# Audio tower kernel: token scores of a group over four column tiles instead of three

## The chip, the cores and the metric

The kernel runs on one core of a Trainium2 chip. The metric is the device time of one execution in microseconds (us); the time before is the median of three runs.

Engine names are those of the profile: PE is TensorE's matmul, PEld its weight load, DVE is VectorE, ACT is ScalarE, POOL is GpSimd, SP is SyncE. L623 is line 623 of the kernel.

## The reference, cut to what matters

The input x is 128 batches of 64 features by 750 time steps, in f32. Eight steps at a time are pooled into one of 94 tokens, and two further blocks (attention over the 94 tokens, then a gated feed-forward attention) are added to the pooled tokens.

```python
def _L0_tok_ref(x, w, b):                       # k = 8
    pad = -T % k                                # 750 -> 752
    xp = x.reshape(B, F, nw, k).transpose(0, 2, 3, 1)
    scores = jnp.einsum('bwkf,of->bwko', xp, w) + b
    weights = jax.nn.softmax(scores, axis=2)    # over the 8 steps of a token
    return jnp.sum(xp * weights, axis=2)
h = _L0_tok_ref(x, L0_tok_w, L0_tok_b)
h = h + _L0_attn_ref(_layernorm(h), ...)
h = h + _L0_ffn_ref(_layernorm(h), ...)
```

The change touches the first of the three blocks alone.

## The kernel before

**Staging.** The 128 batches are worked on in 32 quads of four. A pair of batches (2 x 64 features) fills the 128 partitions of one slot of `xs`, with 750 of 768 time columns in use: six chunks of 128. Token scores are made for a *group* of four pairs, that is for two quads at once: 16 groups. Each engine runs a hand-written order in `quad(q)`: an iteration g does one step of each stage for quads of different age (scores for g+3 or g+2, pooling for g+2 and g+1, attention for g and g-1, feed-forward for g-2 to g-10), and semaphore waits stand between them. Every second iteration holds a `tok_score` (called the *score iteration* here), the iterations between hold the rest of the token softmax and its turn (the *turn iteration*).

**Token scores.** `tok_score` (L614) multiplies, for each of the four slots and each of its six chunks, a 32-column slice of `tw` (in it the weight stands in two columns, all else is zero) with the chunk. The output has 32 rows, two of which (one for each batch of the pair) are of use; the others add zero. The output rows 32·jj to 32·jj+31 of PSUM bank 2 choose the column tile jj of the array: three tiles, eight products each, 24 in all, 96 rows. An f32 product is recorded as two MATMULs and two LDWEIGHTS.

**Softmax and turn.** `soft_tok` (L1321, DVE) takes the maximum over 8 steps, adds the bias and subtracts, `exp_tok` (L1085, ACT), `norm_tok` (L1331, DVE), then `tok_turn` (L636, PE) turns 96x128 to 128x96 in PSUM and `copy_tok` (L1088, ACT) copies it to `tok_pT`.

**Pooling.** For each quad `turn` (L610, PE) turns twelve chunks of x in three rounds f of four (f = 0 and 1: chunks 0 to 3 of the one or the other pair; f = 2: chunks 4 and 5 of both), each into one PSUM bank, and `scale_x` (L1349, DVE) multiplies a bank of 512 columns by the token weights in `tok_pT` into `xt`: one instruction for each round. `pool_x` (L631, PE) sums.

**Order around the change.** In a score iteration PE does: `score(0)` (L689), `layer2`, `mix3` (L793), `score(1)`, `give_outT` (L707), `tok_score` (L623), `score(2)` (L689), `turn(f=2)` (L610), `mix3` (L789), `give_out` (L716), `score3(0)` (L758 and L763; it waits for `scale_x` f = 2, which frees bank 3, and for the second exponentials), `turn_x` (L675), `turn_p3(5)` (L778), `turn_p3(4)` (L778; it waits for the third exponentials, which free its bank 5), and so on. DVE does `soft_tok` (it waits for `tok_scored`), `least(2)` (L1398), `scale_x` f = 2 (L1349), `guard` (L1438), `add_out`, `stats3`, `soft(0)` (L1427 and L1430; PE's second `score3`, L758, waits for it) without a break of its own. ACT does `exp_s` three times (L1119, 8 ACTIVATEs and 8 reads of the accumulator each); each waits for its `least`.

In a turn iteration `tok_turn` stands between `layer2` and `mix3` on PE, and `copy_tok` on ACT between `copy_cT` (L1124) 1 and 2, ahead of the three `exp_s`.

Of the kernel before, what the change touches and what calls it, by code (L numbers as in the profile page):

```python
# [7 lines left out]
ALU = mybir.AluOpType  # L8
# [4 lines left out]
NBATCH, NFEAT, NTIME = 128, 64, 750  # L13
KW = 8
NTOK = -(-NTIME // KW)
TP = 96
# [18 lines left out]
def bcast(ap, axis, n):  # L35

    ap = ap.unsqueeze(axis)
    shape = list(ap.shape)
    shape[axis] = n
    return ap.broadcast_to(shape)  # L40


def audio_tower(nc, x, tok_w, tok_b, attn_q, attn_k, attn_vo, hl_w, hl_b, wq, wk, wv, gate_w, gate_b,
                ln_g, ln_b, fc1_w, fc1_b, fc2_w, fc2_b, fnorm_g, fnorm_b, fgate_w, out):
    with ExitStack() as ctx:
        def sb(name, shape, dt=F32):
            return ctx.enter_context(nc.sbuf_tensor(name, shape, dt))

        def sem(name):
            return ctx.enter_context(nc.semaphore(name))  # L50


        psum = ctx.enter_context(nc.psum_tensor("psum", [128, 8, 512], F32))
# [3 lines left out]
        ident = ident_w[:, :]  # L57
        neg_half = sb("neg_half", [128, 16])
        eps_c = sb("eps_c", [128, 16])

        tokb = sb("tokb", [TP, 1])

        g_w = sb("g_w", [128, 2, 128])
        vo_w = sb("vo_w", [128, HEADS // 2, NFEAT])
# [12 lines left out]
        tok_loaded = sem("tok_loaded")  # L77
# [8 lines left out]
        NSLOT = 12  # L86
        GQ = GP // 2
        NCH = 6
        tw = sb("tw", [128, 62])
        pick = sb("pick", [128, 2, 32])  # L90
        tok_m = sb("tok_m", [TP, 16])
        tok_mb = sb("tok_mb", [TP, 16])
        tok_e = sb("tok_e", [TP, 16, KW])
        tok_l = sb("tok_l", [TP, 16])
        tok_r = sb("tok_r", [TP, 16])
        tok_pT = sb("tok_pT", [128, 2, TP])
        x_loaded = [sem(f"x_loaded{i}") for i in range(NSLOT)]
        tok_maxed = sem("tok_maxed")
        tok_biased = sem("tok_biased")
# [5 lines left out]
        def tok_S(bank):  # L105
            return psum[:, bank, 0:128]

        def tok_P(bank):
            return psum[:, bank, 0:TP]

        def x_bank(bank):
            return psum[:, bank, :]
# [52 lines left out]
        xs = sb("xs", [128, NSLOT, 128 * NCH])  # L165
        xt = sb("xt", [128, 2, 2, NCH, 2, NFEAT])
# [49 lines left out]
        tok_turned = sem("tok_turned")  # L216
# [9 lines left out]
        x_scaled = sem("x_scaled")  # L226
# [191 lines left out]
        def _(pool):  # L418
# [9 lines left out]

            pool.dma_start(tw[0:NFEAT, 30:31], tok_w.rearrange("o f -> f o")).then_inc(tok_loaded, 16)
            pool.dma_start(tw[NFEAT:128, 31:32], tok_w.rearrange("o f -> f o")).then_inc(tok_loaded, 16)  # L430
            pool.dma_start(tokb[:, :], tok_b.partition_broadcast(TP)).then_inc(tok_loaded, 16)
            pool.affine_select(out=ident, in_=ident, compare_op=ALU.not_equal, fill=1.0,
                               base=0, pattern=[[-1, 128]], channel_multiplier=1).then_inc(pool_own, 1)

# [3 lines left out]
            for par in range(2):  # L438
                k = pick[:, par, 16 * par:16 * par + 16]
# [3 lines left out]
            for par in range(2):  # L443
                k = pick[:, par, 16 * par:16 * par + 16]
# [159 lines left out]
        def _(pe):  # L604
# [8 lines left out]

            def tok_score(n, bank):  # L614

                for p in range(2 * GQ):
                    slot = (2 * n + p) % NSLOT
                    pe.wait_ge(x_loaded[slot], 16 * ((2 * n + p) // NSLOT) + 16)
                    for par in range(2):
                        i = 2 * p + par  # L620
                        for jj in range(3):
                            c = 2 * jj + par
                            mm = pe.matmul(tok_S(bank)[32 * jj:32 * jj + 32, :], tw[:, 30 - 2 * i:62 - 2 * i],  # L623
                                           xs[:, slot, 128 * c:128 * c + 128],
                                           start=(i == 0), stop=(i == 4 * GQ - 1))
                mm.then_inc(tok_scored, 1)

            def pool_x(n, bank):
# [4 lines left out]
                mm.then_inc(x_pooled, 1)  # L633

            def tok_turn(bank):
                pe.transpose(tok_P(bank), tok_e[:, :, :].rearrange("p w k -> p (w k)"), ident[0:TP, 0:TP]).then_inc(tok_turned, 1)  # L636

            def make_g(bank):
                pe.wait_ge(attn_loaded, 16 * 4)
# [180 lines left out]
            def quad(q):  # L820
                for v in range(4):
# [137 lines left out]
                    if exists(g + 2, NQUAD) and (g + 2) % 2 == 0:  # L959
                        pe.wait_ge(tok_normed, ((g + 2) // 2) + 1)  # L960
                        if exists(g - 1, NQUAD):
                            pe.wait_ge(at_cT, 4 * g - 3)
                        elif exists(g, NQUAD):
                            pe.wait_ge(at_q, 4 * g + 2)
                        tok_turn(0)
# [15 lines left out]
                    if exists(g + 3, NQUAD) and (g + 3) % 2 == 0:  # L981
                        tok_score(g + 3, 2)
# [99 lines left out]
        def _(act):  # L1082
# [4 lines left out]
            def copy_tok(n, bank):  # L1087
                act.activation(tok_pT[:, n // GQ % 2, :], tok_P(bank), ACT.Copy).then_inc(tok_ready, 1)  # L1088
# [230 lines left out]
        def _(dve):  # L1319

            def soft_tok(n, bank):  # L1321
                G = n // GQ
                s = tok_S(bank)[0:TP, :].rearrange("p (w k) -> p w k", k=KW)
                dve.tensor_reduce(tok_m[:, :], s, AX.X, ALU.max).then_inc(tok_maxed, 1)
                dve.wait_ge(tok_maxed, G + 1)
                dve.tensor_scalar(tok_mb[:, :], tok_m[:, :], tokb[:, :], None, ALU.add).then_inc(tok_biased, 1)
                dve.wait_ge(tok_biased, G + 1)
                dve.scalar_tensor_tensor(out=tok_e[:, :, :], in0=s, scalar=tokb[:, :], in1=bcast(tok_mb[:, :], 2, KW),
                                         op0=ALU.add, op1=ALU.subtract).then_inc(tok_shifted, 1)
# [8 lines left out]

            def scale_x(n, f, bank):
                Q, pT_ = n % GQ, tok_pT[:, n // GQ % 2, :]  # L1340
                if f < 2:
                    p = 2 * Q + f
                    w = pT_[:, 0:64].rearrange("p (c r) -> p c r", c=2)[:, :, 4 * p:4 * p + 4]
                    out_ = xt[:, n % 2, f, 0:4, :, :]
                    out_ = out_.rearrange("p (c e) two f -> p c (e two) f", c=2)
                else:
                    w = pT_[:, 64 + 8 * Q:72 + 8 * Q].rearrange("p (c r) -> p c r", c=2)
                    out_ = xt[:, n % 2, :, 4:6, :, :].rearrange("p c e two f -> p c (e two) f")
                dve.tensor_tensor(out_, x_bank(bank).rearrange("p (c r f) -> p c r f", c=2, r=4), bcast(w, 3, NFEAT),  # L1349
                                  ALU.mult).then_inc(x_scaled, 1)  # L1350

            def split_w():
                dve.wait_ge(ff_loaded, FF_LOADS)
# [169 lines left out]
            def quad(q):  # L1523
                for v in range(4):
# [15 lines left out]
                    if exists(g + 2, NQUAD) and (g + 2) % 2 == 0:  # L1540
                        dve.wait_ge(tok_scored, ((g + 2) // 2) + 1)
                        soft_tok(g + 2, 2)
# [6 lines left out]
                    if exists(g + 1, NQUAD):  # L1549
                        dve.wait_ge(x_filled, 3 * g + 4)  # L1550
                        dve.wait_ge(tok_ready, ((g + 1) // 2) + 1)
                        scale_x(g + 1, 2, 3)
# [29 lines left out]
                    if exists(g + 1, NQUAD):  # L1582
                        dve.wait_ge(x_filled, 3 * g + 5)
                        scale_x(g + 1, 0, 7)
# [14 lines left out]
                    if exists(g + 1, NQUAD):  # L1599
                        dve.wait_ge(x_filled, 3 * g + 6)  # L1600
                        scale_x(g + 1, 1, 6)
# [98 lines left out]
```

## Time and profile before

| what | value |
|---|---|
| time, median of 3 runs | 991.62 us (989.71, 991.62, 997.84) |
| span of the profiled execution | 992.3 us |
| PE busy | 914.0 us (92%), 16320 MATMULs |
| DVE, ACT, POOL busy | 815.1 (82%), 732.1 (74%), 718.3 us (72%) |
| chain that ended last | PE 74%, ACT 16%, DVE 6% |

The profile is one execution. A matmul's record runs to its modelled end, so records overlap; the spacing of starts tells the pace. In the chain of work that ended last, every stretch of time is given to the one instruction that held up the end. The chain alternates from about 110 us to 850 us: a score iteration and a turn iteration take 55.5 us together.

### The profile page before, as it was taken

Reading aid. Unit: us, or ns where it says so; the run is one execution under the profiler, and the core shown is the slowest. Engines: PE = TensorE matmul, PEld = TensorE weight load, DVE = VectorE, ACT = ScalarE, POOL = GpSimd, SP = SyncE. Lnnn points to the kernel's source line nnn. Section 1 sums busy time; section 2 is a strip of 40 time slices with the busy share of each in tenths; the row PEclk is TensorE's granted clock in tenths of the full one; section 3 lists DMA queues with packets and bytes.
Section 4 is the critical chain, followed back from the end, with each engine's and each line's share of the span. In section 5 each row is a group of like instructions: output and inputs, shape, how many; then the busy total and the mean of one; then the engine's idle time right before and its main releaser. Section 6 shows DMA issues by size and latency. Waiting matters only on the chain.

```text
span 992.3 us, 39594 instructions
## 1 busy us (share of the span) xinstructions
PE 914.0 (92%) x16320; PEld 613.4 (62%) x16320; DVE 815.1 (82%) x1884; ACT 732.1 (74%) x2759; POOL 718.3 (72%) x1055
## 2 busy tenths in 40 slices
PE   4798999999999999999999999999999999999841
PEld 3365666666676666666666666666666666556630
DVE  3446677879898898989898888989899888889877
ACT  0565788887888888878888888878878788885520
POOL 2333234577888787887888787888888788879893
PEclk9777999999999999999999999999999999999975
DMA  7301111110110111111111011111100000000000
GB/s 198 104 7 35 41 41 41 41 41 10 45 42 16 36 44 45 45 44 45 44 45 32 19 43 45 44 45 45 45 13 11 10 12 13 14 13 15 16 8 17
DMA packets 40931, 36.48 MB, mean 37 GB/s; under 512 B 27312, under 2 KB 30512, under 8 KB 40752
## 3 DMA queue, kind: packets, MB, share of 16 engines
q1 hardware_dynamic: 40406, 33.91, 12.3%
q8 instruction: 129, 2.11, 0.9%
q14 instruction: 50, 0.41, 0.1%
q10 hardware_dynamic: 250, 0.05, 0.0%
q0 software_dynamic: 96, 0.00, 0.0%
HBM read 25.08 MB, written 3.08 MB: 28 GB/s over the span
## 4 chain that ended last, share of the span: by engine, by line
PE 74%; ACT 16%; DVE 6%; issue 1%; DMA 1%; POOL 1%; POOLq 0%; DVEq 0%
ACT pu L1119 13%; PE psum L778 10%; PE psum L804 8%; PE psum L699 7%; PE psum L727 6%; PE psum L681 5%; PE psum L689 5%; PE psum L763 5%; PE psum L610 4%; PE psum L623 3%; PE psum L631 3%; PE psum L707 2%; PE psum L797 2%; PE psum L817 2%; PE psum L793 2%; PE psum L813 2%
## 5 line engine op out<-in xcount | busy, mean ns | idle before, releaser
L1119 ACT ACTIVATE pu<-psum,mx 128x94 f32<-128x94 f32 x768 | 247.5, 367 | 15.1 <-DVE mx L1398 14.0
L1119 ACT ACTIVATION_READ_ACCUMULATOR pu<-psum,mx 128x1 f32 x768 | 180.1, 235 | 0.0
L474 POOL TENSOR_TENSOR pu<-pu,pr 128x752 f32<-128x752 f32 x96 | 138.4, 1444 | 34.7 <-DVE pr L1402 34.6
L1398 DVE TENSOR_REDUCE mx<-psum 128x8 f32<-128x752 f32 x96 | 90.0, 938 | 89.2 <-PE psum L689 85.1
L1162 ACT ACTIVATE pT<-psum 96x512 f32<-96x512 f32 (+1 forms) x224 | 131.2, 600 | 35.9 <-PE psum L778 32.2
L508 POOL TENSOR_TENSOR st<-st,neg_half 128x12 f32<-128x12 f32 x64 | 145.9, 2280 | 5.0
L778 PE MATMUL psum<-ident_w,pu 128*96 128x128 f32 (+1 forms) x896 | 134.9, 281 | 13.5 <-ACT pu L1119 7.6
L778 PEld LDWEIGHTS psum<-ident_w,pu 128*96 128x96 f32 (+1 forms) x896 | 101.2, 137 | 41.3 <-issue 17.8
L1427 DVE TENSOR_REDUCE mx<-psum 128x16 f32<-128x1536 f32 (+2 forms) x96 | 116.5, 1213 | 12.1 <-PE psum L763 12.1
L1430 DVE TENSOR_TENSOR pu<-psum,mx 128x1536 f32<-128x1536 f32 (+2 forms) x96 | 117.6, 1225 | 3.3
L804 PEld LDWEIGHTS psum<-gx,ct 128*128 128x128 f32 x768 | 94.0, 193 | 13.0 <-issue 12.8
L804 PE MATMUL psum<-gx,ct 128*128 128x84 f32 x768 | 101.9, 276 | 0.0
L689 PE MATMUL psum<-kp,xT 64*32 64x376 f32 x1536 | 83.4, 491 | 8.0 <-ACT pu L1119 6.0
L1406 DVE STREAM_TRANSPOSE pT<-pu 128x768 f32<-128x768 f32 x96 | 87.7, 942 | 0.0
L727 PE MATMUL psum<-x3T,aq 64*128 64x384 f32 x256 | 78.9, 523 | 0.0
L1124 ACT ACTIVATE cT<-psum 128x384 f32<-128x384 f32 x128 | 53.9, 493 | 33.6 <-PE psum L699 33.6
L1166 ACT ACTIVATE oc<-psum 128x336 f32<-128x336 f32 x96 | 43.0, 447 | 46.8 <-PE psum L804 46.7
L1349 DVE TENSOR_TENSOR xt<-psum,tok_pT 128x512 f32<-128x512 f32 x96 | 64.3, 670 | 15.1 <-PE psum L610 15.1
L699 PE MATMUL psum<-pT,xn 32*64 32x384 f32 x1536 | 70.1, 489 | 0.4 <-ACT kp L1147 0.4
L1112 ACT ACTIVATE kp<-psum 128x384 f32<-128x384 f32 x128 | 59.7, 499 | 14.1 <-PE psum L681 14.1
L763 PE MATMUL psum<-kp,sxT 32*32 32x256 f32 (+2 forms) x3072 | 69.3, 390 | 0.0
L1438 DVE SCALAR_TENSOR_TENSOR ct<-sxT,psum 128x512 f32<-128x512 f32 x96 | 65.4, 681 | 3.5 <-PE psum L797 1.5
(184 smaller groups left out, 2158.6 us busy)
## 6 DMA issues: line engine op xcount, KB each, us to landing
xs<-in_x SPq DMA_DIRECT2D x64, 375.0 KB, 3.7
vb<-va SPq DMA_DIRECT2D x32, 128.0 KB, 2.2
out_h<-ho SPq DMA_DIRECT2D x126, 16.0 KB, 1.4
out_h<-ho SPq DMA_DIRECT2D x126, 7.5 KB, 1.4
vc<-va SPq DMA_DIRECT2D x96, 16.0 KB, 2.3
gx<-in_L_ffn_gate_w SPq DMA_DIRECT2D x16, 0.2 KB
fc<-in_L_ffn_fc_w SPq DMA_DIRECT2D x12, 1.0 KB
fc<-in_L_ffn_fc_b SPq DMA_DIRECT2D x12, 0.1 KB
```

What stands on the lines that cost most here:

```text
L474: pool.tensor_tensor(p, p, bcast(pr[:, j, :, :].rearrange("p a b -> p (a b)"), 2, NTOK), ALU.mult).then_inc(at_normed, 1)
L508: pool.tensor_tensor(st[:, k, 3, :], st[:, k, 2, :], neg_half[:, 0:NJ * NH], ALU.pow).then_inc(rstd, 1)
L689: mm = pe.matmul(psum[TB * b:TB * b + TB, (low, high)[par], 0:HP * NTOK], xT[rows, p, b, TB * j:TB * j + TB], kp[rows, p, b, :, 0:NTOK], s ...
L699: mm = pe.matmul(psum[64 * par:64 * par + 64, banks[b], 0:HP * TP], xn[rows, r, ub, 0, :], pT[rows, :, par, :, ub, :], start=(ub == 0), st ...
L727: return pe.matmul(psum[:, bank, 0:NJ * 128], w[rows], x3T[rows, :, :].rearrange("p b t -> p (b t)"), start=True, stop=True)
L763: mm = pe.matmul(psum[QB * b:QB * b + QB, bank + n, 0:NE * w].rearrange("p (e u) -> p e u", e=NE), sxT[rows, p, j, QB * b:QB * b + QB], kp ...
L778: mm = pe.transpose(psum[0:rows, bank, 128 * e:128 * e + 128], src, ident)
L804: mm = pe.matmul(psum[:, bank, GC * e:GC * e + GC], ct3[:, i, 2 * (e % 2) + e // 2 if i == 1 else e, :], gx[:, e, :], start=True, stop=True)
L1119: ins = act.activation(pu[:, j, par, hp, 0:NTOK], psum[:, (low, high)[par], NTOK * hp:NTOK * hp + NTOK], ACT.Exp, bias=mx[:, j, par, hp:hp ...
L1162: act.activation(pT3[j][:, f - (0, 4, 6)[i], :, :, :].rearrange("p e b t -> p (e b t)"), psum[0:rows, bank, :], ACT.Exp).then_inc(p_copied, 1)
L1427: dve.tensor_reduce(mx3[:, i, :, :], S3(j, bank), AX.X, ALU.max).then_inc(shifted, 1)
L1430: dve.tensor_tensor(p, S3(j, bank), bcast(mx3[:, i, :, :], 3, QB * (j + 1)), ALU.subtract).then_inc(shifted, 1)
```

## The change

The 24 products are dealt over four column tiles with six products each. Chunks 0 to 3 of a slot go to tiles 0 to 3; chunks 4 and 5 of two slots go to tiles 0, 1 and 2, 3 in one round. So the scores stand in 128 rows, and the softmax tensors and the turn grow from 96 rows to 128. The rows of a pair's weights lie in other places of `tok_pT`, and for f = 2 they can no longer be addressed together with both halves of `xt` in one instruction: `scale_x` does f = 2 in two instructions of 256 columns.

```diff
-        tok_pT = sb("tok_pT", [128, 2, TP])
+        tok_pT = sb("tok_pT", [128, 2, 128])
...
             def tok_score(n, bank):
-                for p in range(2 * GQ):
-                    slot = (2 * n + p) % NSLOT
-                    pe.wait_ge(x_loaded[slot], 16 * ((2 * n + p) // NSLOT) + 16)
-                    for par in range(2):
-                        i = 2 * p + par
-                        for jj in range(3):
-                            c = 2 * jj + par
-                            mm = pe.matmul(tok_S(bank)[32 * jj:32 * jj + 32, :], tw[:, 30 - 2 * i:62 - 2 * i],
-                                           xs[:, slot, 128 * c:128 * c + 128],
-                                           start=(i == 0), stop=(i == 4 * GQ - 1))
+                for h in range(GQ):
+                    for p in (2 * h, 2 * h + 1):
+                        slot = (2 * n + p) % NSLOT
+                        pe.wait_ge(x_loaded[slot], 16 * ((2 * n + p) // NSLOT) + 16)
+                        for c in range(4):
+                            pe.matmul(tok_S(bank)[32 * c:32 * c + 32, :], tw[:, 30 - 2 * p:62 - 2 * p],
+                                      xs[:, slot, 128 * c:128 * c + 128], start=(p == 0), stop=False)
+                    i = 2 * GQ + h
+                    for f in range(2):
+                        slot = (2 * n + 2 * h + f) % NSLOT
+                        for e in range(2):
+                            k = 2 * f + e
+                            mm = pe.matmul(tok_S(bank)[32 * k:32 * k + 32, :], tw[:, 30 - 2 * i:62 - 2 * i],
+                                           xs[:, slot, 512 + 128 * e:640 + 128 * e], start=False, stop=(h == GQ - 1))
                 mm.then_inc(tok_scored, 1)
...
             def tok_turn(bank):
-                pe.transpose(tok_P(bank), tok_e[:, :, :].rearrange("p w k -> p (w k)"), ident[0:TP, 0:TP]).then_inc(tok_turned, 1)
+                pe.transpose(tok_P(bank), tok_e[:, :, :].rearrange("p w k -> p (w k)"), ident).then_inc(tok_turned, 1)
...
             def scale_x(n, f, bank):
                 Q, pT_ = n % GQ, tok_pT[:, n // GQ % 2, :]
+                i = 2 * Q + f if f < 2 else 2 * GQ + Q
+                w = pT_.rearrange("p (k r) -> p k r", r=32)[:, :, 2 * i:2 * i + 2]
                 if f < 2:
-                    p = 2 * Q + f
-                    w = pT_[:, 0:64].rearrange("p (c r) -> p c r", c=2)[:, :, 4 * p:4 * p + 4]
-                    out_ = xt[:, n % 2, f, 0:4, :, :]
-                    out_ = out_.rearrange("p (c e) two f -> p c (e two) f", c=2)
+                    dve.tensor_tensor(xt[:, n % 2, f, 0:4, :, :], x_bank(bank).rearrange("p (k two f) -> p k two f", k=4, two=2),
+                                      bcast(w, 3, NFEAT), ALU.mult).then_inc(x_scaled, 1)
                 else:
-                    w = pT_[:, 64 + 8 * Q:72 + 8 * Q].rearrange("p (c r) -> p c r", c=2)
-                    out_ = xt[:, n % 2, :, 4:6, :, :].rearrange("p c e two f -> p c (e two) f")
-                dve.tensor_tensor(out_, x_bank(bank).rearrange("p (c r f) -> p c r f", c=2, r=4), bcast(w, 3, NFEAT),
-                                  ALU.mult).then_inc(x_scaled, 1)
+                    w = pT_.rearrange("p (c e r) -> p c e r", c=2, r=32)[:, :, :, 2 * i:2 * i + 2]
+                    for c in range(2):
+                        ins = dve.tensor_tensor(xt[:, n % 2, c, 4:6, :, :],
+                                                x_bank(bank)[:, 256 * c:256 * c + 256].rearrange("p (e two f) -> p e two f", e=2, two=2),
+                                                bcast(w[:, c, :, :], 3, NFEAT), ALU.mult)
+                    ins.then_inc(x_scaled, 1)
```

Left out of the diff: `tokb`, `tok_m`, `tok_mb`, `tok_e`, `tok_l`, `tok_r` and the view `tok_P` grow from 96 to 128 (rows or columns), and the load of the bias is spread over 128 partitions.

## Rows read from the trace of the kernel before

**Rows 1.** The page, busy time: us (share of the span), instructions of each engine

```profile
PE 914.0 (92%) x16320; PEld 613.4 (62%) x16320; DVE 815.1 (82%) x1884; ACT 732.1 (74%) x2759; POOL 718.3 (72%) x1055
```

**Rows 2.** Chain that ended last, score iteration: start us, us, what held the end

```profile
331.68 1.88 PE psum L623 x48
...
334.94 1.01 PE psum L789 x32
...
338.47 0.66 PE psum L778 x4
...
350.98 0.79 PE psum L631 x16
...
387.22 1.88 PE psum L623 x48
```

**Rows 3.** The same chain, turn iteration

```profile
356.79 0.10 PE psum L636
...
356.91 0.03 ACT tok_pT L1088
...
360.50 5.13 ACT pu L1119 x32
...
365.68 0.66 PE psum L778 x4
```

**Rows 4.** The same chain, the start of the kernel

```profile
10.93 3.66 PE psum L623 x48
...
26.12 0.99 POOL xn L469 x2
...
54.04 5.12 ACT pu L1119 x32
```

**Rows 5.** Timeline of PE, score iteration: start us, us, line, records

```profile
336.45 0.24 PE L758 MATMUL psum<-causB,causA 32*128 32x128 bf16 x4
...
340.92 0.66 PE L610 MATMUL psum<-ident_w,xs 128*128 128x128 f32 x4
341.52 0.23 PE L758 MATMUL psum<-causB,causA 32*128 32x128 bf16 x4
```

**Rows 6.** Timeline of DVE, score iteration; in brackets idle before and its releaser

```profile
333.62 0.29 DVE L1324 TENSOR_REDUCE tok_m<-psum 96x16 f32<-96x128 f32 x1 [0.64 <-PE psum L623]
...
335.63 0.68 DVE L1349 TENSOR_TENSOR xt<-psum,tok_pT 128x512 f32<-128x512 f32 x1
336.23 0.67 DVE L1438 SCALAR_TENSOR_TENSOR ct<-sxT,psum 128x512 f32<-128x512 f32 x1
...
339.71 1.76 DVE L1430 TENSOR_TENSOR pu<-psum,mx 128x1536 f32<-128x1536 f32 x1
```

**Rows 7.** Timeline of ACT, score iteration: third exponentials, their first and last

```profile
335.75 0.34 ACT L1119 ACTIVATE pu<-psum,mx 128x94 f32<-128x94 f32 x1 [1.12 <-DVE mx L1398]
...
338.18 0.23 ACT L1119 ACTIVATION_READ_ACCUMULATOR pu<-psum,mx 128x1 f32 x1
```

**Rows 8.** Instructions of L636 and L610: ns min/median/max, first and last start us

```profile
L636 PE MATMUL psum<-ident_w,tok_e x16: 247/248/421, 16.9 to 800.9; 96*128 96x96 f32 x16
...
L610 PE MATMUL psum<-ident_w,xs x384: 272/273/477, 17.2 to 845.5; 128*128 128x128 f32 x192
```

**Rows 9.** Groups by line and shape: out<-in xcount | busy us, mean ns | idle before

```profile
L1349 DVE TENSOR_TENSOR xt<-psum,tok_pT 128x512 f32<-128x512 f32 x96 | 64.3, 670 | 15.1 <-PE psum L610 15.1
...
L1411 DVE TENSOR_TENSOR hj<-psum,hj 128x192 f32<-128x192 f32 x32 | 11.1, 348 | 0.0
...
L1088 ACT ACTIVATE tok_pT<-psum 128x96 f32<-128x96 f32 x16 | 4.0, 253 | 4.6 <-PE psum L636 4.6
...
L1104 ACT ACTIVATE wtok<-psum 128x128 f32<-128x128 f32 x1 | 0.3, 271 | 0.0
```

**Rows 10.** Busy time by window: PE, PEld, DVE, ACT, POOL, clock, DMA, GB/s

```profile
36.00:47.00 11.00, 8.90 (x55) 4.42 (x55) 6.42 (x14) 7.62 (x42) 6.77 (x8) 0.53 0.48 170
...
57.00:71.00 14.00, 13.12 (x93) 11.41 (x94) 5.34 (x19) 6.04 (x26) 5.64 (x7) 0.63 0.01 1
```

More of the change, by code:

```diff
@@ L59, in audio_tower @@
         eps_c = sb("eps_c", [128, 16])
-        tokb = sb("tokb", [TP, 1])
+        tokb = sb("tokb", [128, 1])
         g_w = sb("g_w", [128, 2, 128])
@@ L90, in audio_tower @@
         pick = sb("pick", [128, 2, 32])
[L91 to L95, printed above, removed]
-        tok_pT = sb("tok_pT", [128, 2, TP])
+        tok_m = sb("tok_m", [128, 16])
+        tok_mb = sb("tok_mb", [128, 16])
+        tok_e = sb("tok_e", [128, 16, KW])
+        tok_l = sb("tok_l", [128, 16])
+        tok_r = sb("tok_r", [128, 16])
+        tok_pT = sb("tok_pT", [128, 2, 128])
         x_loaded = [sem(f"x_loaded{i}") for i in range(NSLOT)]
@@ L108, in tok_P @@
         def tok_P(bank):
-            return psum[:, bank, 0:TP]
+            return psum[:, bank, 0:128]
         def x_bank(bank):
@@ L430, in _ @@
             pool.dma_start(tw[NFEAT:128, 31:32], tok_w.rearrange("o f -> f o")).then_inc(tok_loaded, 16)
-            pool.dma_start(tokb[:, :], tok_b.partition_broadcast(TP)).then_inc(tok_loaded, 16)
+            pool.dma_start(tokb[:, :], tok_b.partition_broadcast(128)).then_inc(tok_loaded, 16)
             pool.affine_select(out=ident, in_=ident, compare_op=ALU.not_equal, fill=1.0,
@@ L1322, in soft_tok @@
                 G = n // GQ
-                s = tok_S(bank)[0:TP, :].rearrange("p (w k) -> p w k", k=KW)
+                s = tok_S(bank).rearrange("p (w k) -> p w k", k=KW)
                 dve.tensor_reduce(tok_m[:, :], s, AX.X, ALU.max).then_inc(tok_maxed, 1)
```

## The prediction

> **What bounds the kernel now.** I read the page's busy times first: PE leads with 92% of the span, and DVE stands at 82% [rows 1], so PE's order is the first suspect, but DVE has little to spare. Then I read the chain that ended last, because it tells in which stretch PE is the limit and in which it isn't. It repeats every 55.54 us (387.22 − 331.68 [rows 2]), one score and one turn iteration, and the two halves have different limits.
>
> In the score iteration the chain runs along PE. The 48 records of a group's scores hold 1.88 us of it [rows 2]. But PE isn't alone. DVE has stood idle for 0.64 us when the scores end, and goes from there without a break of its own into the token softmax, `least(2)`, `scale_x` f = 2 and on to `soft(0)` [rows 6]; ACT has been idle for 1.12 us when `least(2)` releases its third exponentials at 335.75, which end at 338.18 + 0.23 = 338.41, just ahead of PE's L778 at 338.47 [rows 2, 7]. And `soft(0)` ends at 339.71 + 1.76 = 341.47, just ahead of PE's L758 at 341.52 [rows 5, 6]. So three engines start from the end of the scores and meet PE again twice, nearly at the same moment. What the scores give back is what the slowest of the three gives back.
>
> In the turn iteration the chain leaves PE at the turn of the token weights (L636), passes through ACT's copy L1088, and stays on ACT through all exponentials until PE's L778 at 365.68 [rows 3]. What PE saves ahead of that is kept; what is added to L636 or L1088 is paid in full.
>
> At the start the first group's scores hold 3.66 us [rows 4]. The second group's lie beside POOL's layernorm (L469 is on the chain at 26.12), the third's beside ACT's exponentials (on the chain at 54.04) [rows 4].
>
> **The change, part by part.**
>
> *Scores.* 48 records in three tiles are 16 rounds; 48 in four tiles are 12. What does a round cost? L789 puts 32 records of the same 128 columns on four tiles, 8 rounds in 1.01 us; L623 has 16 in 1.88. The difference, 0.87 us over 8 rounds, is 0.109 us for a round whether it holds three tiles or four. L631 has four tiles of 128 rows, as the new scores: 16 records in 0.79 us, 4 rounds of 192 columns [rows 2]. Four rounds fewer: 4 × 0.109 = 0.436 us. For the first group a round costs about 3.66/1.88 of that, 0.21 us, so 0.85 us [rows 2, 4]. The products, weight loads and x loads are the same in number; the last round after the last slot's wait is as long as before, so no load is waited for earlier.
>
> *Softmax.* The instructions are the same in number and columns, with 128 rows in place of 96. From two DVE instructions of 128 partitions, L1349 and L1411 (670 and 348 ns for 512 and 192 columns [rows 9]), a column costs 1.0 ns and the rest of a duration is 0.155 us. For the 128 columns of L1324 that gives 0.283 us; with 96 partitions it takes 0.29 [rows 6]. So rows cost nothing: 0, and no bound from these rows reaches further than 0.01.
>
> *Third multiplication.* The 512-column L1349 lasts 0.68 us, but the next DVE instruction starts 0.60 us after it (335.63 to 336.23 [rows 6]). At 1.0 ns a column 512 are 0.52 us, so 0.08 us of the 0.60 is fixed per instruction and the rest of the 0.155 overlaps the neighbour. The second instruction thus adds about 0.07 to 0.08 us, 0.07 taken. Bounds: 0 below; above, no overlap between the two halves at all: 2 × 0.41 = 0.82 against 0.60, 0.22 us. I take the value next to the lower end because the spacing is measured on this very line. The Trainium skill, VectorE: DVE Perf Modes, section "Side-by-side: where the cycles go for N=2048 bf16", counts about 158 cycles of start and fill for an instruction, 0.165 us at 0.96 GHz. That agrees with the 0.155 us in the durations here, but the spacing shows that half of it is hidden; by that figure of the Trainium skill the sum below would be −3.6 in place of −4.8 us.
>
> In the score iteration this 0.07 us comes back on PE. DVE starts 0.436 us earlier (its idle 0.64 us covers that [rows 6]), and so do `least(2)` and ACT's third exponentials (idle 1.12 us [rows 7]). `scale_x` f = 2 ends only 0.37 us earlier, and PE's first `score3`, which waits for it and starts 0.14 us behind its end (336.31 to 336.45 [rows 5, 6]), can move by hardly more. L778 behind it still waits for ACT, so it moves by the 0.436. But `soft(0)` is 0.37 us earlier, and the second `score3` starts right behind it (341.47, 341.52). On PE itself L758 follows L610 by 0.60 us [rows 5]; it would be ready 0.436 earlier, and now waits 0.07. So a score iteration gains 0.37 us; with bounds 0.436 and 0.22. Thirteen groups lie in the repeating part (16 less the three of the start): 13 × 0.37 = 4.8 us.
>
> In the turn iteration DVE's 0.07 us costs nothing: PE waits for ACT there anyway, up to L778 at 365.68 [rows 3]. If that cover were gone, it would be 13 × 0.07 = 0.9 us.
>
> *Turn and copy.* L636 goes from a 96x96 to a 128x128 matmul: 248 to 273 ns, the median of L610 [rows 8]: +0.025. L1088 goes from 96 to 128 columns: 253 to 271 ns (L1104 [rows 9]): +0.02. Behind them on ACT are the last copy and all 24 exponentials, and nothing absorbs them [rows 3]: 0.045 us, rounded to 0.05, in 14 turns of the loop and about 0.05 at the start: +0.75 us. Bounds per turn 0.02 (the copy alone) and 0.10.
>
> *Sum.* −0.85 − 4.8 + 0.75 = **−4.9 us**. The profiled 992.3 us would become 987.4; against the median of the runs, 991.62 (0.7 us lower), **986.7 us**, −0.5%. With the bounds: best −0.85 − 13 × 0.436 + 0.3 = −6.2; worst −0.85 − 13 × 0.22 + 1.5 = −2.2. So 985.4 to 989.4 for this case.
>
> **The rivals.**
>
> *Another engine takes it back: no change.* For it: DVE already delivers `soft(0)` within 0.05 us of PE's need [rows 5, 6], and DVE gets longer. If DVE's softmax instructions slow down with the fourth quarter of rows, or POOL or ACT sets the period, PE waits at L758 for what it saved. Against: DVE's and ACT's idle of 0.64 and 1.12 us stand just ahead of the released work. Only the start remains, and the turn's price: −0.85 + 0.75 = −0.1, 991.5 us. The Trainium skill, TensorEngine Tiling (Array Packing), section "PSUM Bottleneck", warns of this: packing speeds up TensorE, not what empties PSUM. Here the rows that show it are the idle times; they speak for cover.
>
> *The fourth tile does not run beside the others: slower.* If a round of four splits into two turns of 0.109 us, 24 turns replace 16: +0.87 us in each of 13 groups, +1.7 in the first, +0.75 for the turn: 13.8 us, 1005.4 us. It decides from a round of 1.88/12 = 0.157 us on. Rows of L789 and L631, which have four tiles, speak against it [rows 2]; only there the weights are other than 128 by 32 or the columns other than 128.
>
> *The start's clock shifts, either way.* Between 36 and 71 us the granted clock falls to the lower level (1.2 GHz in place of 2.4) for stretches: means of 0.53 and 0.63 with PE busy 8.90 and 13.12 us [rows 10], after PE had waited for ACT and DVE. One such stretch costs up to 8.90 × 0.47 = 4.2 or 13.12 × 0.37 = 4.9 us. The change moves PE's work by 0.85 us against them, so one more or one fewer can fall: 986.7 ± 4.5, 991.2 or 982.2 us. The three runs, which differ by 8.1 us with the same kernel, speak for such shifts; that no step of the change aims there speaks against.
>
> **How the numbers follow.** Forecast 0.60; taken back 0.18; one low stretch more 0.10, one fewer 0.08; fourth tile in turn 0.04. The range goes from the case with a stretch fewer, 982.2 less the 1.3 us by which the best sum is better, to the case with one more, with the worst sum (2.7 us more): 981.0 to 994.0, rounded; outside are the fourth tile and odd runs. About 1% is what a measurement of this kernel can tell from no change. Faster by over 1% (under 981.7) needs a stretch fewer and the best sum: 0.05. Slower by over 1% (over 1001.5) needs the fourth tile in turn: 0.04. Within 1%: 0.91.
>
> **What would show it.** In the profile of the changed kernel: L623's 48 records hold about 1.44 us of the chain in place of 1.88, with 12 rounds; a larger step means that the fourth tile waits. DVE's idle ahead of L1324 falls from 0.64 to about 0.2 us if DVE's own end was the same. L1349 has 64 instructions of 512 and 64 of 256 columns, the latter about 0.41 us long and starting about 0.34 apart; a spacing of 0.41 would give the upper bound. PE's L758 after the first `soft` starts right behind L1430. L636 has 273 ns, L1088 about 0.27 us. Two scores stand 55.54 − 0.32 = 55.22 us apart; if that stays 55.5, the gain was taken back, and the first idle of PE in the iteration says by whom. It would be wrong if the softmax's DVE instructions got longer with 128 rows, or if the start lasted differently by microseconds.

## The result

| | before | changed |
|---|---|---|
| time, median of 6 runs each | 992.68 us (989.71 to 997.84) | 986.92 us (985.44 to 990.96) |
| ratio, 95% interval | | 0.9954 [0.9934, 0.9974] |
| span of the profiled execution | 992.3 us | 984.0 us |
| two scores in the loop, start to start | 55.54 us | 55.07 us |

The kernel is faster by 0.5%, and the forecast was 986.7 us. In the loop it got there with one term other than forecast, and that is what the experiments are about; the start of the kernel differs too, which is told with the sum.

The chain of work that ended last, of the changed kernel (start us, us, what held the end), over one score and one turn iteration, answers to [rows 2, 3]. L621 and L628 are the new scores, L640 the turn, L1092 the copy; L762, L782 and L1123 are the lines that were L758, L778 and L1119.

```profile
327.78 0.57 PE psum L621 x16
328.35 0.22 PE psum L628 x8
328.57 0.44 PE psum L621 x16
329.01 0.22 PE psum L628 x8
...
337.12 0.23 PE psum L762 x4
...
352.38 0.12 PE psum L640
...
352.52 0.03 ACT tok_pT L1092
...
382.85 0.57 PE psum L621 x16
```

The 48 records hold 0.57 + 0.22 + 0.44 + 0.22 = 1.45 us in place of 1.88. From the scores to the turn there are now 352.38 − 327.78 = 24.60 us where there were 25.11 [rows 2, 3]: 0.51 gained. From the turn to the next scores there are 382.85 − 352.38 = 30.47 in place of 30.43: 0.04 paid. So the loop gains 0.47 us each time, not the 0.32 of the forecast, and all of the surplus is in the score iteration: 0.51 us there is more than the 0.37 forecast, and more than the 0.436 that stood as its upper bound. PE's timeline says where it comes from, first before, then changed (it counts each record from its own start, the chain from the end of the one ahead):

```profile
335.88 0.56 PE L716 MATMUL psum<-ident_w,oT 64*64 64x64 f32 x12
...
337.86 1.26 PE L778 MATMUL psum<-ident_w,pu 128*128 128x128 f32 x8
338.96 1.02 PE L804 MATMUL psum<-gx,ct 128*128 128x84 f32 x8
```

```profile
331.55 0.56 PE L720 MATMUL psum<-ident_w,oT 64*64 64x64 f32 x12
332.05 0.23 PE L762 MATMUL psum<-causB,causA 32*128 32x128 bf16 x4
...
333.45 1.20 PE L782 MATMUL psum<-ident_w,pu 128*128 128x128 f32 x8
334.49 0.57 PE L808 MATMUL psum<-gx,ct 128*128 128x84 f32 x4
...
336.45 0.66 PE L610 MATMUL psum<-ident_w,xs 128*128 128x128 f32 x4
```

- PE's first `score3` no longer waits for `scale_x`. It starts 332.05 − 331.55 = 0.50 us behind L720; before, it started 336.45 − 335.88 = 0.57 behind L716 [rows 5].
- `turn_p3(5)` and `turn_p3(4)` (L782) still wait for ACT's third exponentials, but less: 334.49 − 333.45 = 1.04 us in place of 338.96 − 337.86 = 1.10. Without a wait the eight records take 0.89 (the run without the bias addition, below).
- PE's second `score3` now waits for DVE: it starts 337.12 − 336.45 = 0.67 us behind L610, in place of 0.60 [rows 5].

With the scores that is 0.43 + 0.07 + 0.06 − 0.07, about the 0.51. Of these three changes only the last was forecast. The other two waits shrink because DVE's chain gains more than PE's 0.43 us: `soft(0)` ends 337.06 − 327.78 = 9.28 us after the scores begin, in place of 341.47 − 331.68 = 9.79 (rows below and [rows 6]).

DVE's timeline of the changed kernel, the same stretch (in brackets idle time before and its releaser), answers to [rows 6]:

```profile
329.30 0.29 DVE L1328 TENSOR_REDUCE tok_m<-psum 128x16 f32<-128x128 f32 x1 [0.22 <-PE psum L628]
329.62 0.38 DVE L1330 TENSOR_SCALAR tok_mb<-tok_m,tokb 128x16 f32<-128x16 f32 x1
...
331.15 0.75 DVE L1353 TENSOR_TENSOR xt<-psum,tok_pT 128x256 f32<-128x256 f32 x2
331.81 0.68 DVE L1444 SCALAR_TENSOR_TENSOR ct<-sxT,psum 128x512 f32<-128x512 f32 x1
...
335.30 1.76 DVE L1436 TENSOR_TENSOR pu<-psum,mx 128x1536 f32<-128x1536 f32 x1
```

The idle time has fallen from 0.64 to 0.22 us, the two halves of the third multiplication take 331.81 − 331.15 = 0.66 us of DVE in place of 0.60, and `soft(0)` ends at 337.06, just ahead of PE's L762 at 337.12. All this was forecast. What wasn't: the addition of the bias to the maximum, `tok_mb`, takes 0.38 us. The same instruction in the kernel before, on DVE's timeline there:

```profile
333.94 0.54 DVE L1326 TENSOR_SCALAR tok_mb<-tok_m,tokb 96x16 f32<-96x16 f32 x1
```

It is an instruction of 16 columns, and at the start of the kernel it takes 0.23 us. The timelines of POOL, first before, then changed, have the answer:

```profile
333.95 0.97 POOL L469 TENSOR_TENSOR xn<-xc,ln_rs 128x192 f32<-128x192 f32 x2
```

```profile
329.46 0.51 POOL L465 TENSOR_TENSOR xc<-hj,ln_mv 128x192 f32<-128x192 f32 x1
```

Before, `tok_mb` ended at 333.94 + 0.54 = 334.48; POOL's first L469 (two in 0.97 us) began with it, at 333.95, and took about 0.5 us, to 334.45. Changed, it ends at 330.00, and POOL's L465 at 329.46 + 0.51 = 329.97. Both times it ends 0.03 us behind the instruction that POOL was running. Since the scores end 0.44 us earlier in POOL's round, `tok_mb` meets the rest of L465 and not the whole of an L469, and is 0.16 us shorter. So far that is an idea from two timelines; the runs below test it.

One group of the loop is a test of its own. In the sixth, at about 220 us, POOL stands elsewhere beside DVE, and `tok_mb` takes 0.23 us in the kernel before and 0.53 in the changed one. From its scores to the next the chain has 276.14 − 220.79 = 55.35 us before, 0.19 less than in the later groups, and 272.70 − 217.48 = 55.22 changed, 0.15 more: where the addition doesn't get shorter, the distance is the one forecast. In the two runs without the addition (below) the same distance is that of the later groups, 55.36 and 54.98 us.

### The profile page after: what moved, and what is told of

Read it like the earlier page. It is cut to its first block, busy times and chain, and to the rows that moved or that the text cites. A ratio compares the mean times of both kernels' runs of the same rounds, so it can differ in the third digit from the quotient of the medians.

```text
span 984.0 us, 39626 instructions
## 1 busy us (share of the span) xinstructions
PE 903.5 (92%) x16320; PEld 604.0 (61%) x16320; DVE 815.4 (83%) x1916; ACT 732.6 (74%) x2759; POOL 719.0 (73%) x1055
## 4 chain that ended last, share of the span: by engine, by line
PE 75%; ACT 16%; DVE 6%; issue 1%; DMA 1%; POOL 1%; POOLq 0%; DVEq 0%
ACT pu L1123 14%; PE psum L782 10%; PE psum L808 9%; PE psum L703 7%; PE psum L731 6%; PE psum L693 5%; PE psum L685 5%; PE psum L767 5%; PE psum L610 4%; PE psum L635 3%; PE psum L711 3%; PE psum L801 2%; PE psum L821 2%; PE psum L797 2%; PE psum L817 2%; PE psum L621 2%
## 5 line engine op out<-in xcount | busy, mean ns | idle before, releaser
L1123 ACT ACTIVATE pu<-psum,mx 128x94 f32<-128x94 f32 x768 | 248.2, 370 | 8.0 <-DVE mx L1404 6.7
L1123 ACT ACTIVATION_READ_ACCUMULATOR pu<-psum,mx 128x1 f32 x768 | 182.2, 238 | 0.0
L1166 ACT ACTIVATE pT<-psum 96x512 f32<-96x512 f32 (+1 forms) x224 | 131.1, 601 | 34.1 <-PE psum L782 29.9
L782 PE MATMUL psum<-ident_w,pu 128*96 128x128 f32 (+1 forms) x896 | 132.1, 277 | 13.2 <-ACT pu L1123 7.4
L782 PEld LDWEIGHTS psum<-ident_w,pu 128*96 128x96 f32 (+1 forms) x896 | 99.5, 135 | 39.8 <-issue 17.2
L525 POOL TENSOR_TENSOR ft<-ft,fx 128x192 f32<-128x192 f32 x29 | 17.2, 592 | 70.0 <-DVE ft L1512 70.0
```

The source lines that it names most:

```text
L782: mm = pe.transpose(psum[0:rows, bank, 128 * e:128 * e + 128], src, ident)
L1123: ins = act.activation(pu[:, j, par, hp, 0:NTOK], psum[:, (low, high)[par], NTOK * hp:NTOK * hp + NTOK], ACT.Exp, bias=mx[:, j, par, hp:hp ...
L1166: act.activation(pT3[j][:, f - (0, 4, 6)[i], :, :, :].rearrange("p e b t -> p (e b t)"), psum[0:rows, bank, :], ACT.Exp).then_inc(p_copied, 1)
```

## The experiments

Every run's profile gives the distance between two scores, start to start in the chain, which agrees within 0.02 us from the seventh group on (about 275 us; the ones ahead of it differ). The totals of two runs can differ by more than the effects looked for (last section). So the small effects are read from the distance.

### The bias addition reads PSUM (kernel before)

```diff
-                dve.tensor_reduce(tok_m[:, :], s, AX.X, ALU.max).then_inc(tok_maxed, 1)
+                m = psum[0:96, bank, 128:144]
+                dve.tensor_reduce(m, s, AX.X, ALU.max).then_inc(tok_maxed, 1)
...
-                dve.tensor_scalar(tok_mb[:, :], tok_m[:, :], tokb[:, :], None, ALU.add).then_inc(tok_biased, 1)
+                dve.tensor_scalar(tok_mb[:, :], m, tokb[:, :], None, ALU.add).then_inc(tok_biased, 1)
```

> The kernel before, with the token maximum put into PSUM, so that the bias addition that reads it (tok_mb) reads PSUM and not SBUF. Theory (that addition waits for POOL's running instruction, and DVE's chain holds the score iteration): the addition takes about 0.23 us in every group in place of 0.54, DVE is 0.31 us earlier, PE's L758 and L778 stop waiting for DVE and ACT (0.07 + 0.17 us), and two scores stand 55.30 us apart in place of 55.54. Rival A (the addition is long for another reason): it stays at 0.54 us and the distance at 55.54. Rival B (PE alone holds the score iteration): the addition gets shorter and the distance stays 55.54 us.

The instruction (ns min/median/max, first and last start us), and the chain:

```profile
L1327 DVE TENSOR_SCALAR tok_mb<-psum,tokb x16: 229/230/232, 15.6 to 775.5; 96x16 f32<-96x16 f32 x16
```

```profile
330.27 1.88 PE psum L623 x48
...
338.50 0.04 issue
338.53 0.86 PE psum L797 x53
...
385.63 1.88 PE psum L623 x48
```

All 16 take 0.23 us now; in the kernel before the row of the same line has a median of 539 ns. The work and the columns are the same, only the maximum lies elsewhere, so the time above 0.23 us was a wait that this operand in SBUF brings. Rival A falls. The distance is 55.36 us, 0.18 less than before, so the wait did hold the score iteration; Rival B falls too. I expected 0.24. The chain shows the rest: PE now waits at L797 for ACT's copy of `pT` (L1162; the "issue" of 0.04), and ACT's copies had waited 0.30 us for PE's L778. This round from PE over ACT to PE stood right behind the wait that was removed.

### No bias addition at all (kernel before)

```diff
-                dve.tensor_scalar(tok_mb[:, :], tok_m[:, :], tokb[:, :], None, ALU.add).then_inc(tok_biased, 1)
-                dve.wait_ge(tok_biased, G + 1)
-                dve.scalar_tensor_tensor(out=tok_e[:, :, :], in0=s, scalar=tokb[:, :], in1=bcast(tok_mb[:, :], 2, KW),
-                                         op0=ALU.add, op1=ALU.subtract).then_inc(tok_shifted, 1)
+                dve.tensor_tensor(tok_e[:, :, :], s, bcast(tok_m[:, :], 2, KW), ALU.subtract).then_inc(tok_shifted, 1)
```

> The kernel before without the bias addition: the maximum is subtracted from the raw scores (the bias cancels in the softmax). Theory: DVE's chain is 0.58 us shorter, PE is the limit from there, so no more than in before_max_psum: 55.30 us between two scores. Rival B (PE alone): 55.54. A rival in which DVE alone holds the score iteration: 54.96 us.

```profile
328.63 1.88 PE psum L623 x48
...
336.35 0.50 ACT pT L1162
336.85 0.04 issue
336.89 0.86 PE psum L797 x53
...
383.98 1.88 PE psum L623 x48
```

55.35 us, no less than in the run above. Of the time that DVE saves further, 0.23 us go into a new wait ahead of `least(2)` for PE's `score(2)` (L689). So the score iteration of the kernel before lost 0.18 us to DVE's chain, and behind it the limit is PE with ACT's copies of `pT`, which the chain now runs through.

### Twelve rounds on three tiles (kernel before, a fourth of the products left out)

```diff
-                    for par in range(2):
+                    for par in range(2) if p < 3 else ():
...
-                                           start=(i == 0), stop=(i == 4 * GQ - 1))
+                                           start=(i == 0), stop=(i == 5))
```

> The kernel before, three tiles, with the products of a group's fourth pair left out: 12 rounds in place of 16; one instruction for the third multiplication, 96 rows. Theory: DVE starts 0.436 us earlier and the bias addition takes 0.38 in place of 0.54 us by the new phase to POOL: 54.95 us between two scores (55.10 if the addition keeps 0.54). Rival (the fourth tile gives something of its own): 55.3 us or more.

```profile
328.74 1.44 PE psum L623 x36
...
383.73 1.44 PE psum L623 x36
```

54.99 us, 0.55 less, and `tok_mb` took 0.39 to 0.41 us in these groups. Twelve rounds on three tiles hold 1.44 us and twelve on four tiles 1.45: a round costs the same with a fourth tile, and the tile gives nothing beyond the four rounds that it saves.

### The third multiplication in two instructions (kernel before)

```diff
-                dve.tensor_tensor(out_, x_bank(bank).rearrange("p (c r f) -> p c r f", c=2, r=4), bcast(w, 3, NFEAT),
-                                  ALU.mult).then_inc(x_scaled, 1)
+                    for c in range(2):
+                        ins = dve.tensor_tensor(xt[:, n % 2, c, 4:6, :, :],
+                                                x_bank(bank)[:, 256 * c:256 * c + 256].rearrange("p (e two f) -> p e two f", e=2, two=2),
+                                                bcast(w[:, c, :].rearrange("p (e two) -> p e two", e=2), 3, NFEAT), ALU.mult)
+                    ins.then_inc(x_scaled, 1)
```

> The kernel before with the third multiplication in two instructions, all else as it was. Theory: 0.07 us more between two scores, 55.61, with the bias addition at 0.54 us. Rival (hidden): 55.54. Rival (the halves do not overlap): 55.76 us.

```profile
331.80 1.88 PE psum L623 x48
...
387.43 1.88 PE psum L623 x48
```

55.63 us: 0.09 more, near the 0.07 expected, and `tok_mb` takes 0.55 us as before. The split is on the path of the kernel before.

### The changed kernel without the bias addition

The same edit as above.

> The changed kernel without the bias addition (the bias cancels in the softmax). Theory: in the changed kernel PE's L762 still waits 0.08 us for DVE, so two scores come to stand 55.00 us apart in place of 55.08, and PE is the limit of the score iteration; against before_no_bias (55.36) the change alone is then 0.436 - 0.05 - some 0.02 = 0.36 us. Rival (DVE still holds all of it): 54.66 us.

```profile
328.38 0.57 PE psum L621 x16
...
334.22 0.89 PE psum L782 x8
...
383.36 0.58 PE psum L621 x16
```

54.98 us, 0.09 less than the changed kernel's 55.07: PE's waits at L782 (0.15) and at L762 (0.07) are gone, and one of 0.11 for ACT's copy of `pT` (L1166) has come ahead of L801. With no wait on POOL in either kernel, the change alone is 55.35 − 54.98 = 0.37 us from score to score: 0.43 of the four rounds less about 0.05 for the dearer turn and copy.

### The changed kernel with the third multiplication in one instruction

It takes the weights from the rows of the kernel before.

```diff
-                    w = pT_.rearrange("p (c e r) -> p c e r", c=2, r=32)[:, :, :, 2 * i:2 * i + 2]
-                    for c in range(2):
...
+                    w = pT_[:, 64 + 8 * Q:72 + 8 * Q].rearrange("p (c r) -> p c r", c=2)
+                    out_ = xt[:, n % 2, :, 4:6, :, :].rearrange("p c e two f -> p c (e two) f")
+                    dve.tensor_tensor(out_, x_bank(bank).rearrange("p (c r f) -> p c r f", c=2, r=4), bcast(w, 3, NFEAT),
+                                      ALU.mult).then_inc(x_scaled, 1)
```

> The changed kernel with the third multiplication in one instruction of 512 columns, which takes the weights from the rows of the kernel before (so the pooled tokens are other than the reference's). Theory: DVE's chain is 0.07 to 0.09 us shorter and PE no longer waits at L762: 55.00 us between two scores. Rival (the split costs nothing): 55.08.

In its chain the scores start at 328.78 and 383.82 us: 55.04 us, 0.03 less than the changed kernel, not 0.07 to 0.09. Between "nothing" and the forecast: PE's wait at L762 is gone, but the split costs the changed kernel only 0.03 to 0.04 of its 0.07 us in the loop. Without the bias addition the distance is 0.06 less again. What still stands in the way is PE's wait at L782: its records hold 1.06 us of the chain here and 0.89 there. They wait for the third exponentials, which `least(2)` releases, and in DVE's order that stands ahead of the third multiplication.

### Six rounds (changed kernel, half of the products left out)

```diff
-                        for c in range(4):
+                        for c in range(4) if h == 0 else ():
...
-                    for f in range(2):
+                    for f in range(2) if h == 0 else ():
...
-                                           xs[:, slot, 512 + 128 * e:640 + 128 * e], start=False, stop=(h == GQ - 1))
+                                           xs[:, slot, 512 + 128 * e:640 + 128 * e], start=False, stop=True)
```

> The changed kernel with the products of a group's third and fourth pair left out: 6 rounds in place of 12, 0.65 us less on PE. Theory (DVE's chain starts with the scores and has only 0.22 us of idle left ahead of it): DVE starts 0.22 us earlier, and the bias addition may start ahead of POOL's instruction (0.23 us in place of 0.38): 54.71 us between two scores, 54.86 if the addition keeps 0.38. Rival (PE alone): 54.43.

```profile
326.31 0.57 PE psum L621 x16
...
380.92 0.58 PE psum L621 x16
```

DVE's timeline there:

```profile
327.25 0.36 DVE L1468 SCALAR_TENSOR_TENSOR yc<-st,ft 128x192 f32<-128x192 f32 x1
327.53 0.28 DVE L1328 TENSOR_REDUCE tok_m<-psum 128x16 f32<-128x128 f32 x1
327.85 0.23 DVE L1330 TENSOR_SCALAR tok_mb<-tok_m,tokb 128x16 f32<-128x16 f32 x1
```

54.61 us: 0.46 less where PE alone would give 0.65 and where I expected 0.36. DVE has no idle left, and `tok_mb` begins ahead of POOL's L465 (at 328.00) and takes 0.23 us, as expected. POOL's L462 is still running then (327.06 + 0.86 = 327.92) and doesn't lengthen it. The missing 0.1: L1328 starts 0.08 us before the end of L1468, so the slack was 0.22 + 0.08 = 0.30 us, and 0.30 + 0.15 = 0.45. So the next cut of the scores would have been worth little more than two thirds of its PE time.

### The copy of the turned weights on DVE (changed kernel)

```diff
-                    if exists(g + 3, NQUAD) and (g + 3) % 2 == 0:
-                        act.wait_ge(tok_turned, ((g + 3) // 2) + 1)
-                        copy_tok(g + 3, 0)
...
                         least(g, 0, 6, 7)
+                    if exists(g + 2, NQUAD) and (g + 2) % 2 == 0:
+                        dve.wait_ge(tok_turned, ((g + 2) // 2) + 1)
+                        copy_tok(g + 2, 0)
```

Here `copy_tok` is a `tensor_copy` of DVE.

> The changed kernel with the copy of the turned weights on DVE, behind the first minimum of the turn iteration, in place of ACT. Theory (the turn iteration runs from the turn through ACT's copy to the exponentials): ACT no longer waits for the turn, the exponentials start right behind the minimum, about 0.32 us earlier: 54.76 us between two scores. Rival (PE's next scores wait for DVE's copy, or DVE has no room): 55.08 or more.

ACT's timeline of a turn iteration:

```profile
353.84 0.34 ACT L1120 ACTIVATE pu<-psum,mx 128x94 f32<-128x94 f32 x1
...
356.78 0.33 ACT L1130 ACTIVATE oT<-psum 128x192 f32<-128x192 f32 x1 [0.24 <-PE psum L711]
```

In its chain the scores start at 328.78 and 383.88 us, 55.10 apart: nothing gained. The exponentials start earlier, but after the first eight ACT waits for PE's L711 (`give_outT`), because the copy of `oT` stands there in its order. It starts 356.78 − 328.78 = 28.00 us behind the scores, and the same copy in the changed kernel at 355.78 − 327.78 = 28.00. The wait for the turn has become a wait for L711 that ends at the same moment. So the chain runs through the turn and ACT's copy, but taking the copy out of ACT's order isn't enough to gain.

### All together (changed kernel)

No bias addition, the copy on DVE, and ACT's copy of `oT` in the middle of the second exponentials.

```diff
-            def exp_s(j, low, high):
+            def exp_s(j, low, high, between=None):
                 for par in range(2):
+                    if par and between:
+                        between()
...
-                    if exists(g, NQUAD):
+                    def late_oT():
                         act.wait_ge(at_outT, g + 1)
                         copy_oT(4)
...
-                        exp_s(1, 0, 1)
+                        exp_s(1, 0, 1, late_oT if exists(g, NQUAD) else None)
```

> The changed kernel without the bias addition, with the copy of the turned weights on DVE, and with ACT's copy of oT in the middle of the second exponentials in place of ahead of them. In after_dve_copy ACT then waited 0.24 us there for PE's L711, and a wait for it took the place of the wait for the turn. Theory: with that wait covered, the exponentials of a turn iteration end 0.3 us earlier: 54.66 us between two scores against 54.98 in after_no_bias; against the kernel before about 13 x 0.88 + 0.85 = 12 us less, ratio 0.988. Rival (a third wait takes their place): 54.98 us, ratio 0.994.

The chain of a turn iteration, and of the distance:

```profile
326.57 0.57 PE psum L621 x16
...
350.55 0.95 DVE mx L1402
...
351.53 3.95 ACT pu L1122 x24
355.48 0.22 ACT oT L1132
355.70 3.85 ACT pu L1122 x24
...
359.60 0.66 PE psum L782 x4
...
381.15 0.58 PE psum L621 x16
```

979.39 us against 991.30 for the kernel before on the same chip, ratio 0.9871 [0.9850, 0.9892]; 54.58 us between two scores, 0.08 less than expected; where these 0.08 come from stays open. The exponentials now run from the first minimum to the end with no wait, and the turn isn't in the chain any more. This version is faster than both kernels: the changed one had a ratio of 0.9954 [0.9934, 0.9974] to the kernel before. The later copy of `oT` did not run without the other two edits.

## Why the prediction was right, and where it wasn't

**Which engine bounds which iteration: right.** The chain said PE with DVE and ACT close behind in the score iteration, ACT in the turn iteration. Without its wait on POOL DVE gives back only 0.18 us of 55.54, and PE, with ACT's copies of `pT` between, holds the rest; with six rounds DVE holds it.

**Rounds: right.** 0.109 us a round, four tiles as three: 1.45 us on four tiles, 1.44 on three with the same 12 rounds. In the first group the scores end 2.82 us after they begin (11.54 to 14.36 in the chain) in place of 3.66 [rows 4]: 0.84, forecast 0.85.

**Third multiplication: right on DVE, half of it on the distance.** 0.06 us more of DVE in the changed kernel, forecast 0.07, and PE waits 0.07 us for it at L762, as forecast. But one instruction in place of two gives back only 0.03 of the distance, because PE's wait at L782 stays; in the kernel before, the split costs 0.09.

**Turn and copy: right.** L640 has a median of 273 ns, and L1092 takes 0.28 us where L1088 took 0.25 [rows 9]; 0.04 us were paid in the turn iteration, forecast 0.05:

```profile
L640 PE MATMUL psum<-ident_w,tok_e x16: 272/273/474, 16.7 to 792.8; 128*128 128x128 f32 x16
```

**Softmax: the mis-sized term.** I put it at 0 because rows cost nothing, and checked that on L1324 only. That holds: L1328 takes 0.29 us with 128 rows as L1324 with 96. But an instruction of the same length in columns can have a wait inside its duration, and that wait moves when the instruction moves. `tok_mb` measured 0.16 us less in twelve of the thirteen groups from the fourth on and 0.30 more in the sixth, 1.6 us in sum; the distance was forecast at 55.22 and came out at 55.07. By that the bound of a score iteration fell too: the prediction took PE's own 0.436 us as the most that it can gain, but in the kernel before PE was already waiting for DVE at L758 and for ACT at L778, these waits got shorter, and 0.51 came out. The prediction named slower softmax instructions as what would make it wrong, and looked for the risk in the rows, not in POOL.

**The sum.** In the profiled pair the fourth scores come 111.35 − 109.00 = 2.35 us earlier. From there to the last scores the kernels take 664.64 and 659.40 us, so the loop gained 5.2 where the forecast had 4.8 − 0.7 = 4.1 net. Behind them 0.7 are left of the 8.3 us by which the spans differ. The medians differ by 5.8, the forecast was 4.9, and the ratio's interval is 2.6 to 6.6 us. That the time hit 986.7 to 0.2 us is luck: the median of the kernel before rose by 1.1 us with three more runs, the loop gave 1.1 more than forecast, and start and end of the kernel differ by some microseconds from run to run. In the profiled pair, the stretch at the start (time, PE, PEld, DVE, ACT, POOL busy, granted clock, DMA, GB/s; first before, then changed):

```profile
87.00:101.00 14.00, 13.23 (x165) 9.05 (x163) 8.83 (x11) 3.60 (x8) 2.96 (x3) 0.51 0.01 1
```

```profile
87.00:101.00 14.00, 12.94 (x194) 9.37 (x194) 8.83 (x11) 5.42 (x13) 3.00 (x3) 0.76 0.00 1
```

Before, PE's clock was granted at 1.2 GHz through this stretch; in the changed kernel it was back at 2.4 GHz for half of it (0.76). So the rival of a shorter low stretch came about in this pair, and the fourth scores come 2.3 us earlier, not 0.85. Whether the change makes that likelier or it fell so, these runs don't settle: in the nine runs of the experiments the mean of this stretch lies between 0.51 and 0.64, whichever kernel they come from.

**The rivals.** "Taken back" fell with the distance, the fourth tile in turn with the 1.45 us.

## What to carry to other kernels

Where several engines start from one event and meet again, what an earlier event gives is what the slowest of them gives, with the idle time ahead of each as its cover; here 0.436 us of matrix work became 0.51 because the waits of the other two moved as well. Measure the distance from one round of a loop to the next in the trace, not the total, when the effect is a few tenths of a per cent. And before an instruction's duration goes into a sum, compare it with the shortest of its own line: where it is twice that, as `tok_mb` was here, the rest can be a wait, and it changes when anything near it moves.

## What the runs showed of the hardware

A DVE TENSOR_SCALAR of 16 columns from SBUF to SBUF took between 0.23 and 0.54 us. Where it was longer than 0.25, it ended about 0.03 us behind the L465 or L469 of POOL that ran beside it. With its tensor operand in PSUM it took 0.23 us in all 16 groups, with POOL as busy as before (719.4 and 718.3 us). The profile shows the wait as a longer duration, not as idle time.

The Trainium skill, SBUF — State Buffer, section "Who interferes with whom", states a rule: a `tensor_scalar` on SBUF operands can run in a mode that takes the port pair which DVE shares with GpSimd, and then whichever of the two comes first holds the pair for its whole instruction, and the other blocks. The trace agrees where POOL ran L465 or L469, and in the run with six rounds the addition that came ahead of L465 took 0.23 us. It doesn't agree for POOL's L462: in the fourth group of that run the addition lay wholly inside it (111.01 to 111.25 in 110.51 to 111.36) and took 0.23 us. That POOL in its turn waits for DVE no run here shows.

A fourth column tile cost nothing beside three: 12 rounds of three tiles held 1.44 us, 12 of four tiles 1.45.

The granted clock at the end of the kernel differed too. After PE had run out of dense work, at about 940 us, it rose again for a while in the kernel before, and stayed at 1.2 GHz in before_split (windows as above, kernel before first):

```profile
947.00:960.00 13.00, 8.00 (x104) 6.94 (x104) 8.71 (x23) 4.16 (x11) 11.05 (x16) 0.78 0.04 8
```

```profile
947.00:960.00 13.00, 10.19 (x101) 8.75 (x102) 6.61 (x12) 3.71 (x9) 9.18 (x14) 0.51 0.03 7
```

For about the same records (104 and 101) PE was busy 8.00 us in the one and 10.19 in the other. The span of before_split is 996.0 us, 3.7 more than that of the kernel before, of which the stretch from the fourth to the last scores explains 665.69 − 664.64 = 1.05 us. That is why no total of a single run is used above.
